# Attention row maxima: banks filled with pieces of several heads and tiles, mask by a TensorE product

## The edit

The pieces of all heads and tiles are packed into full banks of 512 columns. There are four sorts of pieces: 0, the diagonal 128 x 128 blocks (two tiles by two heads to a bank); 1, the 128 keys before the diagonal block of odd tiles (two tiles by two heads); 2, the 256 keys before that (two heads of one tile); 3, the first 512 keys of tiles 4 to 7. Two banks are filled together, one for each half of the stacked rows. A bank of sort 0 starts with a product of an identity by the mask, on which the score products accumulate. VectorE reduces every bank by one plain maximum with 1, 2 or 4 pieces to it, into `pieces`; after the last bank of a half it takes the maximum over the four sorts into `tops`. A group has 36 banks in place of 48, and 88 score products and 8 mask products in place of 48 score products.

```diff
-    def products(tiles):
-        return [(h, qt, k0, min(k0 + BANK, (qt + 1) * P))
-                for qt in tiles for p in range(2) for k0 in range(0, (qt + 1) * P, BANK) for h in (p, 2 + p)]
-    EARLY, LATE = products(range(HT)), products(range(HT, TT))
+    def fills(tiles):
+        pairs = [(0, tiles[n:n + 2]) for n in range(0, len(tiles), 2)]
+        pairs += [(1, tuple(qt for qt in tiles if qt & 1))]
+        pairs += [(kind, (qt,)) for kind in (2, 3) for qt in tiles if qt & 1 << kind - 1 for _ in range(kind - 1)]
+        seen = {}
+        for kind, qts in pairs:
+            p = seen.setdefault((kind, qts), -1) + 1
+            seen[kind, qts] = p
+            yield kind, tuple(qts), (p,) if kind == 3 else (0, 1)
+
+    def early_keys(kind, qt):
+        return {0: qt, 1: qt & 6, 2: qt & 4, 3: 0}[kind] * P
+
+    def halves(pairs):
+        return [pair + (x,) for pair in pairs for x in range(2)]
+
+    EARLY, LATE = list(fills(tuple(range(HT)))), list(fills(tuple(range(HT, TT))))
+    LAST_MAX = [halves(pairs)[-1] for pairs in (EARLY, LATE)]
...
-            for m in share[:cut]:
+            for m in halves(share[:cut]):
                 yield ("max", g + 1) + m
...
# TensorE
-                        k = A.fill(pe, step)
-                        rows, _ = heads(h // 2)
-                        pe.matmul(bankA[:, k, 0:k1 - k0], sq[rows, slot(g, b), h % 2, qt * P:(qt + 1) * P],
-                                  sk[rows, slot(g, b), h % 2, k0:k1], start=True, stop=True).then_inc(A_filled, 1)
+                        ks = [A.fill(pe, step[:-1] + (n,)) for n in range(2)]
+                        width = P << max(sort - 1, 0)
+                        parts = [(qt, p) for qt in qts for p in ps]
+                        if sort == 0:
+                            for k in ks:
+                                pe.matmul(bankA[:, k, :], c.identb[:], c.later[:].rearrange("p n k -> p (n k)"),
+                                          start=True, stop=False)
+                        for n, (qt, p) in enumerate(parts):
+                            k0 = early_keys(sort, qt)
+                            for half_of, k in enumerate(ks):
+                                rows, _ = heads(half_of)
+                                last = pe.matmul(bankA[:, k, n * width:(n + 1) * width], sq[rows, slot(g, b), p, qt * P:(qt + 1) * P],
+                                                 sk[rows, slot(g, b), p, k0:k0 + width], start=(sort > 0), stop=(sort > 0 or n == len(parts) - 1))
+                                if n == len(parts) - 1:
+                                    last.then_inc(A_filled, 1)
                     elif kind == "top":
                         g, half = a
-                        A.wait_emptied(pe, ("max", g) + (EARLY, LATE)[half][-1])
+                        pe.wait_ge(merged, 2 * nth(g, b) + half + 1)
...
# VectorE
-                        before = first_top[:, h, qt % HT:qt % HT + 1]
-                        if k1 < (qt + 1) * P:
-                            ringA.emptied(dve.tensor_reduce(before, bankA[:, k, 0:n], AX.X, ALU.max))
-                        else:
-                            if k0:
-                                A.wait_emptied(dve, ("max", g, h, qt, 0, BANK))
-                            ringA.emptied(dve.tensor_tensor_reduce(bankA[:, k, 0:n], bankA[:, k, 0:n], c.later[:, BANK - n:BANK], 1.0,
-                                                                   before if k0 else -3e38, ALU.add, ALU.max,
-                                                                   tops[:, half, h, qt % HT:qt % HT + 1]))
+                        first, apart = qts[0] % HT, qts[-1] - qts[0]
+                        to = pieces[:, half, sort, 2 * x + ps[0]:2 * x + ps[-1] + 1, first:first + apart + 1:max(apart, 1)]
+                        ringA.emptied(dve.tensor_reduce(
+                            to.rearrange("p h q -> p q h"),
+                            bankA[:, k, :].rearrange("p (q h n) -> p q h n", q=len(qts), h=len(ps)), AX.X, ALU.max))
+                        if a[1:] == LAST_MAX[half]:
+                            A.wait_emptied(dve, step)
+                            dve.tensor_reduce(tops[:, half], pieces[:, half].rearrange("p s h q -> p h q s"), AX.X, ALU.max
+                                              ).then_inc(merged, 1)
```

More of the change, by code:

```diff
@@ L448, in __init__ @@
         self.upto = sb("upto", [P, P], BF16)
-        self.later = sb("later", [P, BANK], BF16)
+        self.later = sb("later", [P, 4, P], BF16)
+        self.identb = sb("identb", [P, P], BF16)
         self.slot = sb("slot", [P, P], F16)
@@ L498, in make_more_constants @@
                        pattern=[[1, P]], channel_multiplier=-1).then_inc(c.made, 1)
-    pool.affine_select(out=c.later[:], in_=c.later[:], compare_op=ALU.is_ge, fill=-4e6, base=BANK - P,
-                       pattern=[[-1, BANK]], channel_multiplier=1).then_inc(c.made, 1)
+    pool.affine_select(out=c.later[:], in_=c.later[:], compare_op=ALU.is_ge, fill=-4e6, base=0,
+                       pattern=[[0, 4], [-1, P]], channel_multiplier=1).then_inc(c.made, 1)
     pool.iota(c.slot_i[:], pattern=[[1, P]], base=1, channel_multiplier=0).then_inc(c.made, 1)
@@ L508, in convert_constants @@
     dve.wait_ge(c.converted, 1)
+    dve.tensor_copy(c.identb[:], c.ident[:]).then_inc(c.converted, 1)
     dve.tensor_copy(c.digit_f[:], c.digit_i[:, :, 0]).then_inc(c.converted, 1)
@@ L1415, in attention_block, with spread_over @@
     LAST = (HT - 1, N - 1)
-    def products(tiles):
-        return [(h, qt, k0, min(k0 + BANK, (qt + 1) * P))
-                for qt in tiles for p in range(2) for k0 in range(0, (qt + 1) * P, BANK) for h in (p, 2 + p)]
-    EARLY, LATE = products(range(HT)), products(range(HT, TT))
+    def fills(tiles):
[13 more added lines that the diff above has]
+    LAST_MAX = [halves(pairs)[-1] for pairs in (EARLY, LATE)]
     SIZES = [G * (HALF - max(kt - HT * half, 0) * P + 3 * HALF) for half, kt in SETS[:N - 1]]
-    def spread_over(products, sizes):
-        ends = [round(len(products) * sum(sizes[:n]) / sum(sizes)) for n in range(len(sizes) + 1)]
-        return [products[ends[n]:ends[n + 1]] for n in range(len(sizes))]
+    def spread_over(pairs, sizes):
+        ends = [round(len(pairs) * sum(sizes[:n]) / sum(sizes)) for n in range(len(sizes) + 1)]
+        return [pairs[ends[n]:ends[n + 1]] for n in range(len(sizes))]
     SHARES = spread_over(EARLY, SIZES[:3]) + spread_over(LATE, SIZES[3:])
@@ L1455, in group @@
                 yield "sums", g, 0
-            for m in share[cut:]:
+            for m in halves(share[cut:]):
                 yield ("max", g + 1) + m
@@ L1504, in attention_block @@
                    + [("stack", 4)] + VALUES + [("qk", 5, 0), ("qk", 5, 1), ("spill", 5)]
-                   + [("max", 4) + m for m in EARLY] + [("top", 4, 0), ("stack", 5)] + [("max", 4) + m for m in LATE] + [("top", 4, 1)]
+                   + [("max", 4) + m for m in halves(EARLY)] + [("top", 4, 0), ("stack", 5)] + [("max", 4) + m for m in halves(LATE)] + [("top", 4, 1)]
                    + list(once(group(4, first=True), {})))
@@ L1533, in attention_block @@
         oT = sb("oT", [P, T], F32)
-        first_top = sb("first_top", [P, G, HT], F32)
+        pieces = sb("pieces", [P, 2, 4, G, HT], F32)
         tops = sb("tops", [P, 2, G, HT], F32)
@@ L1547, in attention_block @@
         stacked = [sem(f"stacked{k}") for k in range(2)]
-        spilled, top_in = sem("spilled"), sem("top_in")
+        spilled, top_in, merged = sem("spilled"), sem("top_in"), sem("merged")
         masked, ex_used = (sem(n) for n in ("masked", "ex_used"))
@@ L1751, in walk @@
                     elif kind == "max":
-                        g, h, qt, k0, k1 = a
-                        if a[1:] == EARLY[0]:
+                        g, sort, qts, ps, x = a
+                        if x == 0:
+                            continue
+                        if (sort, qts, ps) == EARLY[0]:
                             pe.wait_ge(stacked[g % 2], STACKING * turn_of(g, b))
-                        k = A.fill(pe, step)
-                        rows, _ = heads(h // 2)
-                        pe.matmul(bankA[:, k, 0:k1 - k0], sq[rows, slot(g, b), h % 2, qt * P:(qt + 1) * P],
-                                  sk[rows, slot(g, b), h % 2, k0:k1], start=True, stop=True).then_inc(A_filled, 1)
+                        ks = [A.fill(pe, step[:-1] + (n,)) for n in range(2)]
[13 more added lines that the diff above has]
+                                    last.then_inc(A_filled, 1)
                     elif kind == "top":
                         g, half = a
-                        A.wait_emptied(pe, ("max", g) + (EARLY, LATE)[half][-1])
+                        pe.wait_ge(merged, 2 * nth(g, b) + half + 1)
                         k = A.fill(pe, step)
@@ L1782, in walk @@
                         if i == 0:
-                            pe.wait_ge(padded, 1)
```

(20 more changed lines are left out.)

## The program it belongs to

```python
x = x + 0.5 * ffn(layernorm(x), ...)
h = layernorm(x) @ W1 + b1                      # 16 heads, d = 16
q, k, v = split(h)
w = einsum('bhqd,bhkd->bhqk', q, k) / 4.0
w = softmax(w * mask - (1 - mask) * 1e6)        # mask: lower triangle
x = x + einsum('bhqk,bhkd->bhqd', w, v) @ Wp + bp
x = x + 0.5 * ffn(layernorm(x), ...)
```

## Where the time went without the edit

| what | value |
|---|---|
| median of 3 runs | 1719.15 us (1718.92 to 1719.8) |
| profiled execution | 1718.21 us, span 1716.5 us |
| busy over the span | PE 88%, PEld 63%, DVE 68%, ACT 51%, POOL 29% |
| busy in 700 to 800 us (within the attention) | PE 88.27, PEld 47.59, DVE 78.64, ACT 45.42, POOL 11.88 us |
| granted TensorE clock, 500 to 600 and 700 to 800 us | 0.69 and 0.95 |
| max products (L1757) | 768 |
| reductions (L1934) | 256, 685 ns each |
| fused instructions (L1938) | 512, each followed by a read of its accumulator |

### Its profile

The page is one execution under the profiler, slowest core; times in us unless marked ns, Lnnn a source line. Parts: engine busy times, 40 slices in busy tenths (PEclk is TensorE's granted clock), DMA queues, the critical chain, the costliest instruction groups (busy, mean ns, idle before and its releaser), DMA issues. The chain is left out here.

```text
span 1716.5 us, 29446 instructions
## 1 busy us (share of the span) xinstructions
PE 1514.3 (88%) x10384; PEld 1089.7 (63%) x10384; DVE 1171.2 (68%) x3642; ACT 871.5 (51%) x1706; POOL 493.0 (29%) x453
## 2 busy tenths in 40 slices
PE   3499999999966888988999889988977899999996
PEld 2278889999953434443445444543456788899996
DVE  7687765667526787787776877777757678556651
ACT  1165665576620545534554445434436566656663
POOL 2123454445440121111210121112112334544453
PEclk8589999999985889988899889988689999999998
DMA  7345545465325332235323233333005544435552
GB/s 240 100 148 128 128 122 145 99 161 148 60 43 97 86 87 63 62 87 135 63 62 82 79 76 74 71 80 87 26 14 173 118 128 115 121 92 135 124 124 25
DMA packets 103185, 172.06 MB, mean 100 GB/s; under 512 B 11200, under 2 KB 83776, under 8 KB 99904
## 3 DMA queue, kind: packets, MB, share of 16 engines
q1 hardware_dynamic: 78464, 136.08, 29.2%
q0 software_dynamic: 24576, 34.10, 11.5%
HBM read 123.48 MB, written 50.59 MB: 101 GB/s over the span
## 5 line engine op out<-in xcount | busy, mean ns | idle before, releaser
L1847 ACT ACTIVATE expo_a<-bankB_a 128x1024 f32<-128x1024 f32 (+3 forms) x384 | 299.1, 810 | 317.9 <-PE bankB_a L1774 315.7
L1160 DVE TENSOR_TENSOR h_lo<-act_f,h_hi 128x512 fp32r<-128x512 f32 x256 | 177.1, 692 | 241.8 <-ACT h_hi L1113 241.0
L1757 PE MATMUL bankA_a<-sk_a,sq_a 63*128 63x512 f32 (+3 forms) x768 | 252.0, 460 | 66.8 <-DVE first_top_a L1934 22.8
L1111 ACT ACTIVATE act_f<-up 128x512 f32<-128x512 f32 x256 | 155.0, 606 | 292.9 <-PE up L1003 291.9
L1020 PE MATMUL down<-w_hi,h_hi 128*128 128x256 f32 x1024 | 294.4, 288 | 0.0
L1020 PE MATMUL down<-w_lo,h_hi 128*128 128x256 f32 x1024 | 290.2, 283 | 0.0
L1020 PE MATMUL down<-w_hi,h_lo 128*128 128x256 f32 x1024 | 290.2, 283 | 0.0
L1757 PEld LDWEIGHTS bankA_a<-sk_a,sq_a 63*128 63x128 f32 x768 | 120.3, 208 | 250.6 <-DVE first_top_a L1934 104.8
L1682 POOL TENSOR_SCALAR_AFFINE_SELECT expo_a<-expo_a 128x512 f32<-128x512 f32 x128 | 81.6, 639 | 549.2 <-ACT expo_a L1847 549.2
L1003 PE MATMUL up<-xs_hi,w_hi 128*128 128x512 f32 x512 | 210.8, 412 | 3.7 <-DVE xs_lo L1138 3.7
L1003 PE MATMUL up<-xs_lo,w_hi 128*128 128x512 f32 x512 | 204.2, 399 | 0.0
(11 more groups left out here) (232 smaller groups left out, 2337.2 us busy)
## 6 DMA issues: line engine op xcount, KB each, us to landing
w_in<-in_L_ffn_w_dram SPq DMA_DIRECT2D x60, 1024.0 KB, 5.5
table<-row_n SPq DMA_DIRECT2D x8, 1056.0 KB, 5.7
row_n<-x SPq DMA_DIRECT2D x8, 1024.0 KB, 10.2
sq_a<-q_rows SPq DMA_DIRECT2D x32, 256.0 KB, 5.3
sk_a<-k_rows SPq DMA_DIRECT2D x32, 256.0 KB, 7.1
xin<-in_L_attn_x_dram SPq DMA_DIRECT2D x4, 1024.0 KB, 9.4
q_rows<-qk_hi_a SPq DMA_DIRECT2D x16, 256.0 KB
q_rows<-qk_lo_a SPq DMA_DIRECT2D x16, 256.0 KB
```

Source lines behind the costliest of these rows:

```text
L1111: act.activation(act_f[:, j % 2, :], up[:, j % 2, :], ACT.Gelu)
L1160: dve.tensor_tensor(h_lo[:, k % HR, :], act_f[:, j % 2, :], h_hi[:, k % HR, :].bitcast(F32), ALU.subtract).then_inc(h_ready, 1)
L1757: pe.matmul(bankA[:, k, 0:k1 - k0], sq[rows, slot(g, b), h % 2, qt * P:(qt + 1) * P], sk[rows, slot(g, b), h % 2, k0:k1], start=True, stop ...
L1847: ringB.emptied(act.activation(ex[:, i % NX, p:G:2, 0:HALF - cols(i)], bankB[:, p, :, 0:HALF - cols(i)], ACT.Exp, scale=SCALE))
```

## On the chip

The edit cost 0.62% of the run time.

The changed kernel takes 1729.03 us (median of 20 runs, 1723.61 to 1736.71) against 1719.11 us before (20 runs, 1705.62 to 1731.95): ratio 1.0062, 95% interval 1.0044 to 1.008. It is slower by about 10 us; 21 us faster was forecast. The profiled execution took 1735.96 us (span 1734.2 us), one of the slower ones, so the two traces stand 17.7 us apart.

A forecast was written before the change was run, and what follows sets the result against it. The prediction took VectorE to bound most steps and TensorE a group's start; -49 (VectorE's work) + 6 (merge wait) + 22 (TensorE's added work) = -21 us gave 1698 us, range 1670 to 1730.

The forecast's parts named there:

- What bounds the kernel: In the attention, VectorE, busy 78.64 of 100 us, sets the pace in most steps; TensorE does at a group's start.
- VectorE's gain: In the attention's maxima, VectorE's work falls by 49 us over 16 groups, most of it on the path.
- The forecast's own terms, 26.56 and 23.54 us a group: VectorE's maxima per group: before, 16 x 0.64 + 32 x 0.51; after, 36 x 0.64 and two merges of 0.25.
- The mid-point of the narrowest and the widest fused maximum: VectorE's 32 fused maxima a group before the change, taken at about 0.51 us each, between 0.745 and 0.28.
- The merge: Maxima must be merged before TensorE turns them: an estimated 0.2 us more in 32 places, 6 us.
- TensorE's added work: Mask products (2 us a group) and narrower score products (2 us): 64 us over 16 groups, two thirds hidden, 22 on the path.
- a row of 0.50 us of two products: Profile pair of products on TensorE, from which each 512-column mask product was put at 0.25 us.
- the estimate of 2 us for 40: On TensorE, 40 more, narrower score products a group, with a weight load each, cost an estimated 2 us.
- The way to slower: TensorE, filling both banks ahead of the next scores, bounds more steps: 43 + 6 - 25, about 1743 us; slower had chance 0.28.

## Looking back

### Why the prediction was wrong

The main cause: the change made VectorE's work shorter by 33 us, and two things that it put into the hand-over of the three banks between TensorE and VectorE together took more than that. The mask product, at the head of a bank that VectorE waits for, costs 31 us (without it, and so without the causal mask in the maxima, the kernel takes 1697.67 us in place of 1729.03). The wait for two free banks of a ring of three, before either is filled, costs 18 us (with the second wait moved to the second bank's first product it takes 1710.89 us). VectorE's wait for products of its maxima grew from 69.5 to 143.7 us. A lower granted clock is not the cause: it is 0.920 in the middle of the runs after and 0.910 before.

- **What bounds the kernel.** The prediction held that VectorE sets the pace in most steps, by its busy time of 79 of 100 us, so that most of what it saves comes off the time and most of TensorE's added work is hidden behind it. This step failed. VectorE and TensorE hand three banks back and forth in one order, and where each waits for the other, the round trip of the banks sets the pace: 1.64 us for a pair in the first group, where VectorE works for 1.29. VectorE's busy time between 700 and 800 us fell from 78.64 to 72.22 us, and the kernel became slower.
- **VectorE's gain: 49 us forecast, 33 measured** (busy 1171.2 to 1138.0 us). The forecast's own terms, 26.56 and 23.54 us a group, give 48. The mid-point of the narrowest and the widest fused maximum, with the whole read of the accumulator, was too high: VectorE's 413 us before (33.2 us, and 371.2 + 8.3 us of reductions and merges after) less 167.2 us of reductions is 246 us for 512 fused maxima, 0.48 us each in place of 0.51. These missing 16 us are a good part of the 31 us between forecast and measurement, but by themselves they leave a gain.
- **The merge: 6 us forecast for its wait.** The maxima of a half are merged before TensorE turns them. TensorE's wait ahead of the turn grew from 11.1 to 13.3 us in the 16 places where it stood idle, and the merges cost 0.26 us each, as estimated (0.25). No run left the merge out, but the kernels with 1697.67 and 1710.89 us keep it and are faster than the one before, so it is not what made the change slower.
- **TensorE's added work: 64 us, a third of it on the path, 22 us.** That two thirds would be hidden failed for the mask products: 0.25 us each was forecast, and 31 us came off for 128 of them, 0.245 each, when they were left out, so hardly any of it was hidden where VectorE waits. That the price came out is partly luck: it is half of a row of 0.50 us of two products on different halves of the rows, which in the trace start 3 ns apart and run side by side, while two mask products come one after the other. The same 128 products put ahead of the weighing, in the bank of the sums, cost 7.6 us, at a higher granted clock (0.926 against 0.917); with the clock taken out, by two runs of the kernel before that differ by 22 us for 0.017, an estimated 19. The narrower products weren't measured by themselves; the estimate of 2 us for 40 is 0.05 us each. In the trace eight 128-wide products that take the two halves of the rows in turn need 0.66 us, 0.08 each, as long as four of one half. The Trainium skill's page TensorEngine Tiling (Array Packing), section Overview, gives up to 2x for a contracted size of 64 or less. The trace agrees: twice the products in the same 0.66 us.
- **What the sum lacked: the wait for two banks.** The way to slower named TensorE filling both banks ahead of the next scores, but as TensorE work that counts in full, and at 1743 us. It is a wait and no work: in the first group a pair of plain banks comes round every 1.64 us where VectorE needs 1.29, and TensorE stands for 0.84 us of each round. Put on the kernel before, alone, the same wait made it 60 us slower (1779.08 us), of which a lower granted clock (0.895 against 0.910) is an estimated 20.
- **The first group.** Its maxima take 35.7 us in place of 28.1; the wait for two banks alone, on the kernel before, makes them 35.4. They stand alone, at the lower TensorE clock (0.50 granted), so that nothing hides the turns. With one bank at a time there alone, the stretch takes 30.9 us and the kernel 1722.64 us, 6.4 us less than the changed kernel.

The simpler cure, one bank after the other in all groups, made it slower (1752.3 us): it gave up the turn of the two row halves, with a mask product between them, which is worth about 41 us by the run that kept the turn and moved the second wait (1710.89 us).

Open: the two prices (31 and 18 us) were taken one at a time and overlap in part, and no run had both edits (with VectorE's 33 us they would make 16 us slower, and 10 were measured); how much of the mask's price is hidden at the other place by a higher granted clock (0.926 against 0.917) and how much by idle time; and why the wait for two banks costs 60 us, or some 40 without the clock, with the old maxima but 18 with the new.

### What to carry to other kernels

When an engine gets less to do, ask what it will wait for next: with two engines around a ring of three banks, count the round trip (wait for a free bank, fill, wait for the fill, empty) and not the busy time. Take each bank just before its first use, also where two are filled together, and keep work that only prepares a bank out of the stretch in which the other engine stands waiting. When products of two row halves are to run side by side, alternate them in the program, with work that needs all rows ahead of them; an edit that fills one bank after the other, with a mask product or a wait between, loses that.

### What was not expected of the hardware

Eight 63-row products of 128 columns in turn on the two halves of the rows, into two banks, took 0.66 us; four on one half took 0.66 us too. The program need not alternate them: with one bank at a time, four of one half followed by four of the other took 0.67 us (at 805.79) where nothing stood between, while with a mask product between, each four took 0.66. A mask product of 128 rows and 512 columns has no such partner: two and the change to the next products take 0.52 us (806.47 to 806.99), 0.26 each.
